# Mixture-of-experts tiles that read their gate rows from the dispatched rows instead of gathering them

**Profiler page.** One profiled execution on the slowest core, in us unless ns is written; L12 is line 12 of the kernel. 1 busy time (PEld: TensorE's weight loads), 2 busy tenths in 40 slices (PEclk: granted clock), 3 DMA queues, 4 the chain that ended last, 5 costly groups with the idle time before them and its releaser, 6 DMA issues. The chain is left out here.

```text
span 2390.0 us, 50078 instructions
## 1 busy us (share of the span) xinstructions
PE 1815.2 (76%) x13676; PEld 1187.8 (50%) x13677; DVE 1516.3 (63%) x4216; ACT 1105.4 (46%) x2280; POOL 1074.5 (45%) x1147
## 2 busy tenths in 40 slices
PE   4995888766588999999496899989987141078884
PEld 2773444355576888888362223333225131067673
DVE  3654878377455666666385888888835784145553
ACT  2662556444463444444371567666763442133331
POOL 0443878502662555555184122222210234758785
PEclk8996767675668999999796799999978555589997
DMA  4234445020663555555455122222100114477776
GB/s 149 97 128 146 146 147 155 17 90 2 234 208 72 79 71 76 79 75 70 120 187 171 62 73 73 73 74 73 37 1 23 43 36 153 150 117 121 116 118 133
DMA packets 271646, 238.64 MB, mean 100 GB/s; under 512 B 129532, under 2 KB 230436, under 8 KB 270916
## 3 DMA queue, kind: packets, MB, share of 16 engines
q1 hardware_dynamic: 229604, 157.93, 24.7%
q0 software_dynamic: 41568, 78.74, 16.0%
q10 hardware_dynamic: 320, 0.16, 0.0%
HBM read 115.27 MB, written 104.69 MB: 92 GB/s over the span
## 5 line engine op out<-in xcount | busy, mean ns | idle before, releaser
L1028 ACT ACTIVATE a_probs<-a_pst 128x512 f32<-128x512 f32 (+3 forms) x928 | 419.5, 525 | 241.8 <-PE a_pst L880 240.9
L1950 PE MATMUL m_ph<-m_zh,m_w 128*128 128x256 f16 x2808 | 323.4, 275 | 125.7 <-DMA m_meta<-xs_d 125.6
L1964 PE MATMUL m_py<-m_w,m_zh 128*128 x2808 | 328.3, 277 | 39.7 <-DVE x_res L2021 38.6
L1950 PEld LDWEIGHTS m_ph<-m_zh,m_w 128*128 x2808 | 275.9, 99 | 162.6 <-issue 127.6
L1927 POOL DMA_INDIRECT x_d<-x_res,m_meta x156 | 258.2, 1655 | 214.6 <-DVE x_res L2024 163.5
L1964 PEld LDWEIGHTS m_py<-m_w,m_zh 128*128 128x128 f16 x2808 | 273.9, 99 | 86.1 <-issue 48.7
L974 POOL TENSOR_SCALAR_AFFINE_SELECT a_probs<-a_probs 128x512 f32<-128x512 f32 x256 | 163.2, 637 | 299.4 <-ACT a_probs L1028 297.8
L892 PE MATMUL a_pacc<-a_probs,a_V 128*32 128x128 f32 (+5 forms) x2688 | 272.7, 483 | 10.3 <-POOL a_probs L976 4.8
L880 PE MATMUL a_pst<-a_Qs,a_Ks 50*128 50x192 f16 (+5 forms) x1344 | 233.5, 321 | 57.3 <-ACT a_probs L1028 31.7
L857 PE MATMUL a_pmx<-a_Ks,a_Qs 48*128 48x192 f16 (+4 forms) x1280 | 238.5, 332 | 47.9 <-DMA a_V<-v_d 36.8
L940 DVE TENSOR_REDUCE a_mx<-a_pmx 128x1 f32<-128x512 f32 (+2 forms) x320 | 197.1, 657 | 38.8 <-PE a_pmx L857 24.1
(11 more groups left out here) (213 smaller groups left out, 2794.1 us busy)
## 6 DMA issues: line engine op xcount, KB each, us to landing
xs_d<-a_zero POOLq DMA_DIRECT2D x26, 780.0 KB, 4.2
v_d<-p_vt SPq DMA_DIRECT2D x16, 1024.0 KB, 4.7
parts_d<-p_part SPq DMA_DIRECT2D x64, 256.0 KB, 2.5
a_V<-v_d SPq DMA_DIRECT2D x32, 512.0 KB, 3.9
a_Qs<-parts_d SPq DMA_DIRECT2D x192, 64.0 KB, 2.2
a_Ks<-parts_d SPq DMA_DIRECT2D x192, 64.0 KB, 2.2
x_d<-x_res SPq DMA_DIRECT2D x8, 1024.0 KB, 6.2
x_res<-L_w1T SPq DMA_DIRECT2D x8, 1024.0 KB, 5.6
```

The lines of the kernel that those rows point to most:

```text
L1028: nc.scalar.activation(probs[:, (hg * NV + v) % NPB, h:h + per, q0:q1], src, ACT.Exp, scale=HD ** -0.5 / QK_SCALE ** 2).then_inc(exp_done, 1)
L1950: mm = nc.tensor.matmul(ph[:, (G * par + g) % 4, q * ROWS:(q + 1) * ROWS], self.w1[:, bass.ds(e, 1), c, wp, m * P:(m + 1) * P].rearrange(" ...
L1964: mm = nc.tensor.matmul(py[:, a, 0:D], hh[:, par, m, hp, a * P:(a + 1) * P], self.w2[:, bass.ds(e, 1), m, wp, :].rearrange("p a n -> p (a ...
```

**Old kernel.**

- median of 3 runs: 2384.62 us (2379.22 to 2397.62)
- profiled execution: 2392.65 us, span 2390.0 us
- busy TensorE / VectorE / ScalarE / GpSimd: 1815.2 / 1516.3 / 1105.4 / 1074.5 us
- layer 1, dispatch with weights, 2015 to 2060 us: DMA engines busy 0.64, 215 GB/s
- layer 1, rest of the dispatch, 2060 to 2101.8 us: DMA engines busy 0.35, 111 GB/s
- layer 1, expert tiles, 2101.8 to 2200 us: TensorE busy 88.17 us, GpSimd 73.76 us, DMA engines 0.78
- layer 1, expert tiles, 2200 to 2300 us: TensorE busy 81.28 us, GpSimd 79.86 us, DMA engines 0.75

**Reference program.**

```python
gb = (2 * (gb >= 0) - 1) * jnp.maximum(jnp.abs(gb), 0.25)   # (4, 1, 256)
h = _layernorm(x, axis=-1) * (1 + cb) + sb
x = x + gb * _L1_ffn_ref(h, ...)

def _L1_ffn_ref(x, ln_g, ln_b, rW, rb, W1, b1, W2, b2):
    z = _layernorm(x, ln_g, ln_b)
    probs = jax.nn.softmax(jnp.einsum('bth,he->bte', z, rW) + rb, axis=-1)
    topv, topi = jax.lax.top_k(probs, 2)
    mask = jnp.sum(jax.nn.one_hot(topi, 8) * topv[..., None], axis=-2)
    w = mask / jnp.maximum(jnp.sum(mask, axis=-1, keepdims=True), 1e-08)
    hid = jax.nn.gelu(jnp.einsum('bth,ehf->btef', z, W1) + b1, approximate=False)
    outs = jnp.einsum('btef,efh->bteh', hid, W2) + b2
    return x + jnp.sum(outs * w[..., None], axis=2)
```

**Patch.** In layer 1 alone the dispatched rows become wider: behind the two halves and the metadata each row carries the 256 float32 gates of its token's batch entry (2064 bytes instead of 1040). ScalarE copies the gate row into `zh` in `moe_input`. The buffer `xs_d` of layer 1, its zero fill and the dispatch scatters have the new width. In the tiles of layer 1 the gathers on GpSimd are gone; SyncE loads the gates of a block by a plain DMA from `xs_d`, for tile j+2 after VectorE has finished the output of tile j. Layer 0 keeps its gathers.

```diff
--- before.py
+++ after.py
@@ -30,6 +30,7 @@
 XT = 2 * N_TOK // ROWS + EXPERTS - 1
 META = 8
 WIDE = 2 * D + META
+ROW = (WIDE, WIDE + 2 * D)
 
 EPS = 1e-5
 NEG = -1e30
@@ -143,7 +144,7 @@
 
         self.x_d = nc.dram_tensor("x_d", (N_TOK + ROWS, D), F32, kind="Internal").ap()
 
-        self.xs_d = [nc.dram_tensor(f"xs_d{i}", (XT * ROWS, WIDE // 2), U32, kind="Internal").ap() for i in range(2)]
+        self.xs_d = [nc.dram_tensor(f"xs_d{i}", (XT * ROWS, ROW[i] // 2), U32, kind="Internal").ap() for i in range(2)]
 
 
     def setup(self):
@@ -678,7 +679,7 @@
             st_done, exp_done, cut, cut_done, pv_done, acc_out, oT_done, norm_ch, norm_done = (
                 sem(n) for n in ("st_done", "exp_done", "cut", "cut_done", "pv_done", "acc_out", "oT_done", "norm_ch", "norm_done"))
             cover_set, seen = sem("cover_set"), sem("seen")
-            zero, zeroed = sb("zero", [P, 2, WIDE], F16), sem("zeroed")
+            zero, zeroed = sb("zero", [P, 2, ROW[layer]], F16), sem("zeroed")
             step_over = sem("step_over")
             maxu = self.max_units(layer)
             NM = len(maxu)
@@ -1048,7 +1049,7 @@
                             if s:
                                 pool.wait_ge(pv_done, NV * (s - 1) + 1)
                             dst = self.xs_d[layer][s * A * P:(s + 1) * A * P, :].rearrange("(t p a) n -> p t (a n)", p=P, a=2)
-                            fill = zero[:, :, :].bitcast(U32).rearrange("p a n -> p (a n)").unsqueeze(1).broadcast_to([P, A // 2, WIDE])
+                            fill = zero[:, :, :].bitcast(U32).rearrange("p a n -> p (a n)").unsqueeze(1).broadcast_to([P, A // 2, ROW[layer]])
                             pool.dma_start(dst, fill).then_inc(self.zero_out, 16)
                         pool_step(pool, s % SETS, s, STEPS - 1 - s)
                     pool.wait_ge(self.zero_out, 16 * (XT * ROWS // (A * P)) * (layer + 1))
@@ -1277,7 +1278,7 @@
             self.owner = self.sb(ctx, T + "owner", [P, XT], I32)
             self.lg = self.sb(ctx, T + "lg", [P, TILES, EXPERTS])
             with ExitStack() as inner:
-                self.zh = self.sb(inner, T + "zh", [P, TILES, WIDE], F16)
+                self.zh = self.sb(inner, T + "zh", [P, TILES, ROW[layer]], F16)
                 self.meta = self.zh[:, :, 2 * D:WIDE].bitcast(F32)
                 self.moe_input(layer)
                 self.moe_route(layer)
@@ -1484,7 +1485,7 @@
             zT = sb("zT", [P, 2, DC, P])
             lt = sb("lt", [P, 2, HT, EXPERTS])
             ids = sb("ids", [P, TILES * 4], U32)
-            ids_in, ids_set = sem("ids_in"), sem("ids_set")
+            ids_in, ids_set, gate_put = sem("ids_in"), sem("ids_set"), sem("gate_put")
             ptr = self.ps(ctx, T + "ptr", [P, 2, 512])
             plg = self.ps(ctx, T + "plg", [P, 2, 512])
             pgs = self.ps(ctx, T + "pgs", [P, 512])
@@ -1569,6 +1570,8 @@
                 @block.scalar
                 def _(act):
                     act.wait_ge(eps_set, 1)
+                    if twice:
+                        act.wait_ge(rows_in, 16 * len(KINDS))
                     if not twice:
                         act.wait_ge(small_in, SMALLS)
                         nc.scalar.activation(gsq[:, :, :], self.gw[:, :, :], ACT.Square).then_inc(gsq_ready, 1)
@@ -1594,6 +1597,10 @@
                                 for t in range(HT):
                                     src = self.x[:, bass.ds(HT * n + t, 1), :].rearrange("p a d -> p (a d)") if i == 0 else zs[:, 0, h, t, :]
                                     nc.scalar.activation(zs[:, i, h, t, :], src, ACT.Identity, bias=shift[:, i, h, t:t + 1], scale=rstd[:, i, h, t:t + 1]).then_inc(normed[i], 1)
+                        if twice and (u := at(b, k, FINAL)):
+
+                            n, h, ub = u
+                            nc.scalar.activation(self.zh[:, bass.ds(HT * n, HT), WIDE:ROW[1]].bitcast(F32), rows[:, 2, bass.ds(ub, 1), :].broadcast_to([P, HT, D]), ACT.Copy).then_inc(gate_put, 1)
                         if u := at(b, k, FINAL):
                             n, h, _ = u
                             act.wait_ge(z_ready[NORMS - 1], n + 1)
@@ -1877,6 +1884,7 @@
                 sem(n) for n in ("b2_in", "h_done", "act_done", "thi_done", "tlo_done", "y_done", "y_taken"))
             x_in = [sem(f"x_in{i}") for i in range(2)]
             acc_out, gate_got = self.acc_out, self.gate_got
+            gate_in = [sem(f"gate_in{i}") for i in range(2)]
             acc0 = layer * 32 * XT
             gate0 = [layer * 32 * len(range(par, XT, 2)) for par in range(2)]
             stored = sem("stored")
@@ -1891,16 +1899,29 @@
                         sp.dma_start_transpose(xT[:, par, :, :, :].rearrange("p h c n -> p (h c) n"), rows[:, 0:D].bitcast(F16)).then_inc(x_in[par], 16)
                         sp.dma_start(meta[:, bass.ds(j, 1), :, :].rearrange("p o a m -> p (o a) m"), rows[:, D:D + 4].rearrange("(a p) m -> p a m", p=P)).then_inc(x_in[par], 16)
 
+                    def load_gates(j, par):
+
+                        rows = self.xs_d[layer][bass.ds(j * ROWS, ROWS), :]
+                        sp.dma_start(gt[:, par, :, :], rows[:, WIDE // 2:ROW[1] // 2].bitcast(F32).rearrange("(a p) d -> p a d", p=P)).then_inc(gate_in[par], 16)
+
                     for j in range(2):
                         load(j, j)
+                        if layer:
+                            load_gates(j, j)
                     with sp.Fori(0, (XT - 2) // 2) as r:
                         for par in range(2):
                             j = 2 * r + par
                             sp.wait_ge(h_done, NH * (j + 1))
                             load(j + 2, par)
+                            if layer:
+                                sp.wait_ge(yb_ready, 2 * (j + 1))
+                                load_gates(j + 2, par)
                     for j in range((XT - 2) // 2 * 2, XT - 2):
                         sp.wait_ge(h_done, NH * (j + 1))
                         load(j + 2, j % 2)
+                        if layer:
+                            sp.wait_ge(yb_ready, 2 * (j + 1))
+                            load_gates(j + 2, j % 2)
                     sp.wait_ge(acc_out, acc0 + 32 * XT)
                     if layer == LAYERS - 1:
                         for b in range(B):
@@ -1922,14 +1943,16 @@
 
                         if j or layer:
                             pool.wait_ge(acc_out, acc0 + 32 * j)
+                        pool.wait_ge(x_in[j % 2], 32 * (j // 2) + 32)
                         for a in range(2):
                             pool.wait_ge(yb_ready, 2 * j + a + 1)
                             pool.indirect_dma_start(self.x_d[:, :], bass.IndirectOffsetOnAxis(ap=meta[:, j, a, 0:1], axis=0),
                                                     y[:, j % 2, a, :], None, compute_op=ALU.add).then_inc(acc_out, 16)
 
-                    gates(0)
+                    if not layer:
+                        gates(0)
                     for j in range(XT):
-                        if j + 1 < XT:
+                        if not layer and j + 1 < XT:
                             gates(j + 1)
                         add_rows(j)
                     pool.wait_ge(acc_out, acc0 + 32 * XT)
@@ -2010,7 +2033,10 @@
                         e = nc.vector.value_load(self.owner[0:1, bass.ds(j, 1)], min_val=0, max_val=EXPERTS - 1)
                         if used(j - 1):
                             dve.wait_ge(acc_out, acc0 + 32 * (j - 1))
-                        dve.wait_ge(gate_got[par], gate0[par] + 32 * half + 32)
+                        if layer:
+                            dve.wait_ge(gate_in[par], 16 * half + 16)
+                        else:
+                            dve.wait_ge(gate_got[par], gate0[par] + 32 * half + 32)
                         for a in range(2):
                             dve.wait_ge(y_done, 2 * j + a + 1)
                             src = py[:, a, 0:D]
```

**Estimate beforehand.** GpSimd was taken to pace layer 1's tiles before the change, and a SyncE load chain of 6.35 us a tile after it. 2384.6 - 23 + 7 = 2369 us, range 2343 to 2394.

**Outcome.** Run time went up by 1.5%.

| | before | after |
|---|---|---|
| median | 2390.55 us (2379.22 to 2397.62, 4 runs) | 2426.11 us (2417.59 to 2433.53, 4 runs) |
| ratio | | 1.0146, 95% interval 1.0119 to 1.0174 |
| profiled execution, span | 2390.0 us | 2431.7 us |
| layer 1 norms to the first dispatch scatter | 152.8 us | 154.9 us |
| first to last dispatch scatter | 85.4 us | 88.2 us |

The kernel became slower by 1.5%. Of the 41.7 us between the two profiled spans 31.7 us lie in the tiles of layer 1. The three stretches ahead of them took 2.0 + 2.8 + 1.0 = 5.8 us longer. The other 4 us lie nearly all ahead of the norm stage, and are within the spread of the runs of one kernel. Over the seven profiles the norm stage of layer 1 started between 1836.9 and 1853.2 us, so a few us in a single total say little.

A forecast was written before the change was run, and what follows sets the result against it.

The forecast's parts named there:

- GpSimd sets the pace of the tiles before the change: Layer 1 expert tiles: two gathers and two scatter-adds on GpSimd take about 6.6 of 6.93 us a tile.
- A row load behind the gate load closes a chain: Layer 1 tiles, SyncE: output to output three tiles later takes 19 us, 6.35 us a tile, saving 23 us.
- The forecast's own terms: Layer 1 tile chain: 6.1 us for loads, four half-tile products of 2.9 us, about 1.3 us of VectorE.
- The adds: GpSimd in layer 1 tiles: without gathers, 3.9 us a tile plus the landing of the adds, left unsized.
- The fixed costs of the wide rows: Ahead of layer 1 tiles: 2 us for gate copies plus 5 us for dispatch scatters, 7 us added.
- The gate copies on ScalarE: Layer 1 normalization stage: eight copies of about 1 us each, counted as 2 us since VectorE is busier.
- The scatters: Layer 1 dispatch: 64 scatters of 2064-byte rows stay bound by issue, 1.03 us and 0.3 us each; 5 us counted.
- The doubled zero fill: Zero fill of the wider layer 1 rows: claimed to hide in attention.
- The strongest way to a loss: Layer 1 dispatch and tiles: byte-bound scatters of 1.7 us add 24 us, tiles held at 6.8 us; near 2405 us.

**Why the prediction was wrong.**

Forecast were 2369 us, a gain of 0.65%, with the tiles of layer 1 at 6.35 us each. The kernel took 2426.11 us, 1.0146 of before, with the tiles at 7.74 us each. The difference of 1.39 us over 39 tiles is 54 us, nearly all of the miss of 57 us.

**Main cause.** The gate load was put into SyncE's program with a wait for VectorE's output of tile j, ahead of the row load of tile j+3. TensorE makes the first product (the hidden layer) of tile j+3 before the second product (the output) of tile j+2, and VectorE splits the hidden layer of j+3 before it writes the output of j+2. So the output of j+2 needs the row load of j+3, which now needs the output of j: a closed chain over two tiles. The trace after the change shows it at 14.94 us for two tiles. TensorE waited 57.8 us for row loads within the tiles, 1.1 us before the change, and the first products behind these waits ran in part at a lower granted clock: they took 131.8 us in all instead of 110.4 us. With nothing but the order on SyncE altered, so that no row load stands behind that wait for the newest output, the tiles fell from 301.9 to 279.8 us; the waits for row loads within the tiles were gone, and the first products took 110.3 us.

**Second cause.** The gate transfers themselves, as SyncE issues them, lengthen the row loads and the adds against runs without them. With the wait kept and the transfers cut to one row a tile (old gates used for the rest) the tiles took 278.3 us, and the metadata of a row load landed in 2.6 us instead of 3.3 us. With the altered order as well the tiles took 260.8 us, and the second add of a tile 4.25 us instead of 4.7 us. The hold on the row loads and the transfers cost about the same, 22 and 24 us when one alone is taken away, 41 us together. With the same bytes read by one plain load a tile from GpSimd's queue, where the gathers had stood, and SyncE left to row loads, the tiles took 253.9 us and the kernel 0.9937 of before (0.9913 to 0.9962). So neither the wide rows nor the plain load made the change slow; where and when the load was issued did.

Point by point:

- *GpSimd sets the pace of the tiles before the change.* Right in part. Its busy time in them fell from 209.6 to 124.2 us, and VectorE's wait for gates went away. But the gathers had also filled the time in which the adds land. With the order on SyncE altered, GpSimd waited 130.8 us for its adds, 10.1 us before the change.
- *A row load behind the gate load closes a chain, 19 us from one output to the output three tiles later, 6.35 us a tile.* The mechanism was seen; the size of the chain a tile was the step that failed. By the program order of TensorE the output that waits for that row load is the one two tiles later. The forecast's own terms, less the one tile of products that isn't on the way, give 6.1 + 2 x 2.9 + 1.3 = 13.2 us for two tiles, 6.6 us a tile. Measured were 14.94 us, 7.47 us a tile: 6.5 us from an output to the first product, 2.8 us for that product, 3.6 us until the output starts (activation and split of the hidden layer, where one product of 2.9 us had been counted) and 2.05 us for the output, where 1.3 us had been counted. Of the miss of 1.39 us a tile the two tiles instead of three are 0.25 us and the terms 0.87 us. The last 0.27 us, up to 7.74 us a tile, goes with the slower first products; no run took the clock away alone.
- *The adds.* For GpSimd without gathers the forecast named "3.9 us plus the landing of the adds" a tile and left the landing without a size. It is a floor of its own: with the order altered the second add, issue and landing, took 4.7 us at the median, and the tiles 7.17 us each. So even without the hold this form of the change gains nothing: the kernel took 1.0037 of before (1.002 to 1.0054).
- *The fixed costs of the wide rows.* 7 us were forecast and 5.8 us measured: 2.0 us up to the first scatter (2 us forecast), 3.8 us from there to the first product (5 us forecast). The five later kernels with the same wide rows took only 2.4 to 3.9 us more than the kernel before over these stretches, so 5.8 us is at the high end. The gate copies on ScalarE took 1.04 us each, as estimated. The scatters stayed bound by issue, 1.08 us each with twice the bytes, 1.03 us before. With the gathers put back and the wide rows kept, the tiles took 272.9 us, so the wide pitch costs them 3 us at most in that execution. The doubled zero fill shows no cost: the norm stage behind it started at 1836.9 to 1853.2 us in the kernels with it and at 1848.7 us in the kernel before.
- *The strongest way to a loss, scatters bound by bytes with row loads that hold the tiles, ending near 2405 us.* It had one half right, row loads that hold the tiles, at 6.8 us where 7.74 us came, and one half wrong, scatters bound by bytes.

Not settled: why the adds land sooner when the gate load is issued from GpSimd's queue than from SyncE's in the better order (4.24 us instead of 5.03 us at the median from the start of one add to that of the add that waits for it); the queue and the moment of issue changed together. The kernels with one gate row and the one with the gathers back were timed in one execution each. A gate load from SyncE at another moment, with more gate buffers, wasn't tried.

**What to carry to other kernels.**

A load put into a DMA issuer's program together with a wait holds back all that stands behind it there. Write the chain down by program order, with the tile index on each step (output j, load j+3, first product j+3, output j+2), before dividing its length by a number of tiles. When work is taken off an engine that also waits for its own transfers, size that wait first: it may be the next floor, as 4.7 us for the second add of a tile was here. And try the new load at the place of the one that it replaces; here that alone made the difference between 1.0146 and 0.9937.

**What the hardware showed that was not expected.**

The lower TensorE clock came with the new waits. The first product of a tile took 2.79 us in most tiles after the change, and up to 4.46 us in others, where TensorE had waited ahead of it. Two of them in TensorE's timeline (start, us, operation, wait ahead):

```profile
2243.43 2.79 PE L1973 MATMUL m_ph<-m_zh,m_w 128*128 128x256 f16 x24 [3.11 <-DMA m_meta<-xs_d]
...
2258.17 4.30 PE L1973 MATMUL m_ph<-m_zh,m_w 128*128 128x256 f16 x24 [3.35 <-DMA m_meta<-xs_d]
```

The granted clock in these two stretches (the third figure from the end) was 1.00 and 0.64, the second a mix of the levels of 2.4 and 1.2 GHz. The waits just ahead were nearly alike, 3.11 and 3.35 us, so they alone do not decide it:

```profile
2243.40:2246.30 2.90, 2.79 (x24) 2.26 (x24) 0.00 (x0) 1.20 (x1) 2.37 (x2) 1.00 1.00 189
2258.10:2262.20 4.10, 4.03 (x24) 3.11 (x25) 0.00 (x0) 2.09 (x3) 3.10 (x2) 0.64 0.88 155
```

Since the first product stands on the chain, this lengthened it further: all first products of layer 1 took 131.8 us instead of 110.4 us, though their work is the same, and the mean clock of the stage was 0.91 instead of 0.95. With the order on SyncE altered, and no waits for row loads within the tiles, they took 110.3 us.
